# Graph kernel: gather each edge tile once into a ring in the second edge phase, two product buffers in the first

**Profile.** The page is one execution under the profiler, slowest core; times in us unless marked ns, Lnnn a source line. Parts: engine busy times, 40 slices in busy tenths (PEclk is TensorE's granted clock), DMA queues, the critical chain, the costliest instruction groups (busy, mean ns, idle before and its releaser), DMA issues. The chain is left out here.

```text
span 10077.2 us, 145523 instructions
## 1 busy us (share of the span) xinstructions
PE 7342.1 (73%) x33600; PEld 5301.1 (53%) x33600; DVE 5500.7 (55%) x14178; ACT 4407.6 (44%) x12883; POOL 4374.7 (43%) x4446
## 2 busy tenths in 40 slices
PE   3878888888777888336944777777777777759993
PEld 2555555555555556235733544444444544557883
DVE  3467777777777777651134444444444444563332
ACT  1255656655556553223412444444444444422220
POOL 2045555555555552151044555555555555340004
PEclk6988989988889889658976676666777677659997
DMA  4455555555555554444344333333333333335555
GB/s 144 157 153 150 156 150 154 153 150 148 149 150 152 151 149 123 147 142 126 120 153 151 82 80 79 79 79 79 81 81 79 79 80 80 77 118 171 177 178 160
DMA packets 814111, 1276.28 MB, mean 127 GB/s; under 512 B 274566, under 2 KB 585110, under 8 KB 812734
## 3 DMA queue, kind: packets, MB, share of 16 engines
q0 software_dynamic: 272448, 833.22, 30.3%
q1 hardware_dynamic: 540755, 432.95, 14.3%
HBM read 1070.02 MB, written 211.92 MB: 127 GB/s over the span
## 5 line engine op out<-in xcount | busy, mean ns | idle before, releaser
L694 POOL DMA_INDIRECT att_kv<-kv,att_idx x1872 | 1859.9, 994 | 1887.9 <-issue 1449.9
L694 POOL DMA_INDIRECT gat_att_vst<-ft,gat_att_idx x1872 | 1799.0, 961 | 1513.7 <-DVE gat_att_score L955 876.3
L772 PE MATMUL gat_att_pag<-gat_att_msg,gat_att_S 128*128 128x260 f32 x3744 | 1474.8, 534 | 71.2 <-issue 64.0
L730 PE MATMUL att_pqd<-sum_acc,att_ST 128*128 x3744 | 1120.5, 427 | 362.4 <-ACT att_ST L816 265.5
L772 PE MATMUL att_pag<-att_msg,att_S 128*128 128x264 f32 x3744 | 1162.5, 437 | 92.7 <-DVE att_msg L977 46.5
L772 PEld LDWEIGHTS gat_att_pag<-gat_att_msg,gat_att_S 128*128 128x128 f32 x3744 | 908.5, 269 | 374.1 <-issue 216.4
L730 PEld LDWEIGHTS att_pqd<-sum_acc,att_ST 128*128 128x128 f32 x3744 | 761.9, 212 | 571.8 <-issue 451.3
L816 ACT CAST gat_att_ST<-gat_att_pST 128x256 bf16<-128x256 f32 x936 | 348.4, 372 | 1527.4 <-remote 765.5
L1003 DVE TENSOR_TENSOR sum_acc<-sum_acc,gat_att_pag 128x260 f32 x936 | 395.0, 422 | 1025.5 <-remote 583.0
L772 PEld LDWEIGHTS att_pag<-att_msg,att_S 128*128 128x128 f32 x3744 | 691.0, 205 | 388.3 <-issue 174.1
L816 ACT COPY att_ST<-att_pST 128x256 f32<-128x256 f32 x936 | 346.6, 370 | 1211.8 <-DMA kv<-qkv_row 572.1
(11 more groups left out here) (475 smaller groups left out, 12002.8 us busy)
## 6 DMA issues: line engine op xcount, KB each, us to landing
sexp_w<-in_L_ffn_w_dram SPq DMA_DIRECT2D x112, 1024.0 KB
att_kv<-kv,att_idx POOLq DMA_INDIRECT x1872
gat_att_vst<-ft,gat_att_idx POOLq DMA_INDIRECT x1872
top_row<-tok SPq DMA_DIRECT2D x106, 256.0 KB
ytok<-top_y SPq DMA_DIRECT2D x106, 256.0 KB
kv<-qkv_row SPq DMA_DIRECT2D x50, 520.0 KB
sexp_row<-stok SPq DMA_DIRECT2D x56, 260.0 KB
sy<-sexp_y SPq DMA_DIRECT2D x56, 256.0 KB
```

The costliest lines, as they stand in the source:

```text
L694: pool.indirect_dma_start(row, None, rows_t, IndirectOffsetOnAxis(ap=idx[:, k, 2 * p + i:2 * p + i + 1], axis=0)).then_inc(s_g[p % R], 16)
L730: t = pe.matmul(pqd[p % 2][:, i * D:i * D + D], lhs, acc[:, bass.ds(b + 1, 1), 0:D], start=True, stop=True)
L772: t = pe.matmul(pag[p % 2][:, 0:AW], S[:, gs % RG, 2 * p + i, :], msg[:, p % 2, i, :], start=(i == 0), stop=(i == 1))
```

**Timings so far.**

- time, median of 3 runs: 10075.04 us (10069.9 to 10100.33)
- profiled execution: 10078.91 us, its span 10077.2 us
- TensorE matmuls (PE): 7342.1 us, 73%
- VectorE (DVE): 5500.7 us, 55%
- ScalarE (ACT): 4407.6 us, 44%
- GpSimd (POOL): 4374.7 us, 43%
- mean granted TensorE clock: 0.796
- DMA, mean over the span: 127 GB/s

**Task.**

```python
# N = 12500 nodes, E = 212500 edges sorted by dst, D = 256
# first edge phase (8 heads of 32)
q, k, v = (x @ WQ), (x @ WK), (x @ WV)
score = einsum('ehd,ehd->eh', q[dst], k[src]) / sqrt(32)
alpha = softmax of score over the edges of one dst
out   = segment_sum(alpha[..., None] * v[src], dst)
...
# second edge phase (4 heads of 64)
ft = (feat @ W).reshape(n, 4, 64)
e  = e_src[src] + e_dst[dst]
e  = where(e >= 0, e, 0.2 * e)
a  = softmax of e over the edges of one dst, times dist
out = segment_sum(ft[src] * a, dst)
```

**Modification.** In the second edge phase GpSimd no longer gathers for each slot. It walks the 840 pairs of edge tiles once, in order, into a ring of 24 pairs (`vst`), and starts a pair when the message of the last slot that reads the pair 24 places before it is done, a count that `prepare_edges` works out (`free`) and GpSimd loads into a register. It announces a pair (`s_here`) three pairs later. VectorE loads from two lists (`ring`) the place of a slot's pair and the count to wait for, and loads the place again ahead of the message (`back`). In the first edge phase the product buffer `prod` becomes two, used in turn. `prepare_edges` makes the lists and an index list by tile (`srcN`).

```diff
+                    if b < NT // TN:
+                        sp.dma_start(dr["srcN"][:, b * TN:b * TN + TN], tnat[:, s, 0:TN]).then_inc(s_st[s], 16)
+                    if b == 2:
+                        sp.wait_ge(s_ring, 1)
+                        sp.dma_start(dr["ring"].rearrange("(a c) n -> a c n", a=1), ring[:, :, :]).then_inc(s_copy, 16)
+                        sp.dma_start(dr["free"], free[:, :]).then_inc(s_copy, 16)
...
+                own(v.tensor_scalar(free[:, :], last[:, :], 7, None, ALU.logical_shift_right))
+                own(v.tensor_scalar(free[:, :], free[:, :], float(NBLK - 1), 1.0, ALU.min, ALU.add))
+                own(v.tensor_tensor(free[:, :], free[:, :], islot[0:1, 0:NT // 2], ALU.add))
...
+    RP, BEHIND = VR * GP, 3
...
-        idx = m.sb("idx", [P, RG, G], I32)
+        idx = m.sb("idx", [P, NT] if gat else [P, RG, G], I32)
+        ring = m.sb("ring", [1, RG, 2, GP], I32) if gat else None
+        back = m.sb("back", [1, KR, GP], I32) if gat else None
+        free = m.sb("free", [1, NT // 2], I32) if gat else None
...
-        vst = m.sb("vst", [P, VR, G, VW])
+        vst = m.sb("vst", [P, VR * G, VW])
         kv = None if gat else m.sb("kv", [P, R, 2, RW])
-        prod = None if gat else m.sb("prod", [P, 2 * D])
+        prod = None if gat else m.sb("prod", [P, 2, 2 * D])
...
-                    sp.dma_start(idx[:, k, :], dr["srcT"][:, t]).then_inc(s_fl[k], 16)
+                    if gat:
+                        sp.dma_start(ring[:, k, :, :], dr["ring"][:, bass.ds(g * GP, GP)].rearrange(
+                            "(a c) n -> a c n", a=1)).then_inc(s_fl[k], 16)
+                    else:
+                        sp.dma_start(idx[:, k, :], dr["srcT"][:, t]).then_inc(s_fl[k], 16)
...
+                        sp.dma_start(back[:, k, :], dr["ring"][0:1, bass.ds(g * GP, GP)]).then_inc(s_cl[k], 16)
...
+                    sp.dma_start(idx[:, :], dr["srcN"]).then_inc(s_once, 16)
+                    sp.dma_start(free[:, :], dr["free"]).then_inc(s_once, 16)
...
-                        if gat:
-                            wait(pool, s_front, T - GP + 1)
-                        else:
-                            wait(pool, s_front, T - R + 1)
-                            wait(pool, s_v, T - R + 1)
+                        wait(pool, s_front, T - R + 1)
+                        wait(pool, s_v, T - R + 1)
...
+                def gather_tiles():
+                    pool.wait_ge(s_once, 32)
+                    pool.sem_inc(s_go, 1)
+                    done = None
+                    for t in range(NT // 2 + BEHIND):
+                        if t < NT // 2:
+                            if t >= RP:
+                                f = t - RP
+                                if f % 4 == 0:
+                                    done = nc.values_load_multi_w_load_instructions(
+                                        free[0:1, f:f + 4], engines=[POOL_ENG], min_val=1, max_val=NS)[1]
+                                pool.wait_ge(s_msg, done[f % 4])
+                                pool.sem_inc(s_go, 1)
+                            for i in range(2):
+                                pool.indirect_dma_start(vst[:, t % RP * 2 + i, :], None, rows_t, IndirectOffsetOnAxis(
+                                    ap=idx[:, 2 * t + i:2 * t + i + 1], axis=0)).then_inc(s_g[t % R], 16)
+                        if t >= BEHIND:
+                            pool.wait_ge(s_g[(t - BEHIND) % R], ((t - BEHIND) // R + 1) * 32)
+                            pool.sem_inc(s_here, 1)
+
+                if gat:
+                    gather_tiles()
+                else:
+                    run(pool, gather_slots)
...
+                place = [None, None]
+
                 def products(g, gs, p):
                     T, b = g * GP + p, gs % 2
-                    v.wait_ge(s_g[p % R], arrived(g, p, R))
+                    if gat:
+                        if p == 0:
+                            v.wait_ge(s_fl[gs % RG], use(g, gs) * 48)
+                            v.sem_inc(s_go, 1)
+                        if p % 2 == 0:
+                            place[0] = nc.values_load_multi_w_load_instructions(
+                                ring[0:1, gs % RG, 0, p:p + 2], engines=[DVE_ENG], min_val=0, max_val=RP - 1,
+                                skip_runtime_bounds_check_because="pair modulo RP by prepare_edges")[1]
+                            place[1] = nc.values_load_multi_w_load_instructions(
+                                ring[0:1, gs % RG, 1, p:p + 2], engines=[DVE_ENG], min_val=1, max_val=NT // 2)[1]
+                        v.wait_ge(s_here, place[1][p % 2])
+                    else:
+                        v.wait_ge(s_g[p % R], arrived(g, p, R))
                     v.wait_ge(s_qd, T + 1)
                     if gat:
                         v.tensor_tensor(score[:, b, :, 2 * p:2 * p + 2].rearrange("p h i -> p i h"),
-                                        vst[:, gs % VR, 2 * p:2 * p + 2, D:D + H],
+                                        vst[:, bass.ds(place[0][p % 2] * 2, 2), D:D + H],
                                         pqd[p % 2][:, 0:2 * H].rearrange("p (i h) -> p i h", i=2),
                                         ALU.add).then_inc(s_front, 1)
                     else:
-                        wait(v, s_score, T)
-                        v.tensor_tensor(prod[:, :].rearrange("p (i d) -> p i d", i=2), kv[:, p % R, :, 0:D],
+                        wait(v, s_score, T - 1)
+                        v.tensor_tensor(prod[:, p % 2, :].rearrange("p (i d) -> p i d", i=2), kv[:, p % R, :, 0:D],
                                         pqd[p % 2][:, :].rearrange("p (i d) -> p i d", i=2),
                                         ALU.mult).then_inc(s_front, 1)
 
                 def reduce(g, gs, p):
                     v.wait_ge(s_front, g * GP + p + 1)
                     v.tensor_reduce(score[:, gs % 2, :, 2 * p:2 * p + 2].rearrange("p h i -> p i h"),
-                                    prod[:, :].rearrange("p (i h o) -> p i h o", i=2, h=H),
+                                    prod[:, p % 2, :].rearrange("p (i h o) -> p i h o", i=2, h=H),
                                     AX.X, ALU.add).then_inc(s_score, 1)
 
-                def message(g, gs, p):
+                behind = [None]
+
+                def message(g, gs, p, fresh):
 
                     T = g * GP + p
                     if p == 0:
                         v.wait_ge(s_alpha if gat else s_ca, g + 1)
+                    if gat:
+                        if p % 2 == 0 or fresh:
+                            first = p - p % 2
+                            v.sem_inc(s_go, 1)
+                            behind[0] = nc.values_load_multi_w_load_instructions(
+                                back[0:1, gs % KR, first:first + 2], engines=[DVE_ENG], min_val=0, max_val=RP - 1,
+                                skip_runtime_bounds_check_because="pair modulo RP by prepare_edges")[1]
+                        rows = bass.ds(behind[0][p % 2] * 2, 2)
+                    else:
+                        rows = slice(gs % VR * G + 2 * p, gs % VR * G + 2 * p + 2)
                     wait(v, s_agg, T - 1)
                     v.tensor_tensor(msg[:, p % 2, :, 0:H * VH].rearrange("p i (h o) -> p i h o", h=H),
-                                    vst[:, gs % VR, 2 * p:2 * p + 2, 0:H * VH].rearrange("p i (h o) -> p i h o", h=H),
+                                    vst[:, rows, 0:H * VH].rearrange("p i (h o) -> p i h o", h=H),
                                     alpha[:, gs % 2, :, 2 * p:2 * p + 2].rearrange("p h i -> p i h").unsqueeze(
...
```

More of the change, by code:

```diff
@@ L14 @@
 BF16 = mybir.dt.bfloat16
-SP_ENG, PE_ENG, ACT_ENG, DVE_ENG = (mybir.EngineType.SP, mybir.EngineType.PE, mybir.EngineType.Activation,
-                                    mybir.EngineType.DVE)
+SP_ENG, PE_ENG, ACT_ENG, DVE_ENG, POOL_ENG = (mybir.EngineType.SP, mybir.EngineType.PE, mybir.EngineType.Activation,
+                                              mybir.EngineType.DVE, mybir.EngineType.Pool)
 P = 128
@@ L78, in prepare_edges @@
 def prepare_edges(nc, c, x, src, dst, dist, dr):
-    NPAD, Q4, S4 = NE - E, NT // 8, NS // 4
+    NPAD, Q4, S4, TN = NE - E, NT // 8, NS // 4, 120
     (s_fill, s_copy, s_pad, s_last, s_own, s_lastf, s_wide, s_Z, s_cnt, s_rows, s_t, s_n0, s_n1, s_f, s_rel,
-     s_mask0, s_mask1, s_turn, s_out0, s_out1, s_st0, s_st1, s_ends, s_endw, s_fin, s_fl, s_flw) = sems(
+     s_mask0, s_mask1, s_turn, s_out0, s_out1, s_st0, s_st1, s_ends, s_endw, s_fin, s_fl, s_flw, s_nat, s_ring) = sems(
         nc, "prep", "filled", "x_copied", "padded", "last_loaded", "dve", "last_float", "last_wide", "passed",
         "block_sums", "rows", "tiles", "gathered0", "gathered1", "floats", "rel", "masks0", "masks1", "turned",
-        "copied0", "copied1", "stored0", "stored1", "ends", "ends_written", "ends_loaded", "flags", "flags_written")
```

(59 more changed lines are left out.)

13 lines of the change are left out of this document (7 added, 6 removed).

**Effect.** Run time went up by 2.7%.

The kernel after takes 10369.5 us (median of 8 runs, 10338.7 to 10376.2); the kernel before, run beside it, 10086.2 us. The ratio is 1.0272, 95% interval 1.0254 to 1.0289: 2.7% slower, where 0.5% faster was forecast.

The account below looks back on a forecast made before the run. It took TensorE to set the second edge phase's pace, and VectorE, with TensorE nearly as full, to set the first's only partly. From 10075 us, - 80 (product buffers) + 25 (loads) + 5 (preparation) gave 10025 us, range 9860 to 10190.

Parts of the forecast that it names:

- The new register loads are mostly absorbed, 0.03 us a pair, 25 us.: Second edge phase: VectorE, only 46% busy, absorbs most of three new register loads a pair; 25 us more, an estimate.
- The strongest contrary case: Second edge phase: loads between score and message delay TensorE's aggregation, 0.25 us a pair, 230 us; 10255 us; slower 0.31.
- GpSimd's time is spare, so the gathers bring nothing.: Second edge phase: 192 fewer gathers save 244 us of GpSimd's own spare time; TensorE sets the pace, so no gain.
- The second product buffer wins 0.19 us a pair, of which somewhat under half counts: 80 us.: First edge phase: two buffers end the product's 0.19 us wait for a reduction; 178 us at most, 80 us less taken.
- The preparation: 5 us.: Preparation of the edges: some fifteen small operations and a store are added, costing 5 us.

**Why the prediction was wrong.**

**The main cause.** The kernel lost 2.7% (10369.5 us instead of 10086.2, where 10025 was forecast for it) because two things in the second edge phase delay the steps of VectorE and TensorE, either of which is enough for 2%: register loads of 1.5 us in front of every second score, and gathers that start behind a message instead of behind a score. With VectorE's three loads alone (one gather per slot, started behind a score, as before) the kernel took 10188.6 us against 9995.1, ratio 1.020; with the ring alone (one gather per slot, no loads) 10206.8 us, ratio 1.021. They do not add up: together, in the kernel after, 1.027. With the ring, no loads and the gathers behind a score again the ratio was 1.001.

**"The new register loads are mostly absorbed, 0.03 us a pair, 25 us."** This step failed by its size. Alone they cost 193 us, 0.21 us a pair. The prediction had the number of loads too high: it says three a pair, and as one load takes the values of two pairs they are three in two pairs. They last 2.0 us with the assertion of the count's range, and that price the prediction did not work out. It counted VectorE's idle share (46% busy) as room for them. But three in four of the loads begin within 0.1 us after the start of VectorE's last instruction ahead of them, so the time that this instruction spends waiting hides nothing, and only 0.31 us of the 1.48 us in front of a score lie under work. The loads of the two places alone (0.53 us before a score, 0.53 us before a message) cost next to nothing (ratio 1.0001), the count with its assertion alone (0.96 us) 0.55%, all three (1.48 us before a score) 2.0%. So there was room for about half a microsecond per two scores, and the count's load with its assertion went past it. The strongest contrary case (loads delay TensorE's sums of the messages, 0.25 us a pair, 230 us, 10255 us in all) had the loads right and nearly their size: with the loads alone TensorE waits 101 us in a thousand for messages, against next to none before. It missed the whole by 115 us, as the gathers stood in it at nothing too. TensorE's clock with the loads alone was 0.70, as before.

**"GpSimd's time is spare, so the gathers bring nothing."** This step failed as well: the term was put at nothing and is worth 2%. That fewer gathers save nothing fits: GpSimd went from 549 to 473 us busy in a thousand, and the time did not fall. What was left out is that the change also moves the gathers, since it frees them by a message and not by a score. An engine that is idle 45% of its time was taken to have no say in the pace. With straight code, ring and announcements kept, and the wait put back to the score, the kernel took 10015.8 us (ratio 1.001); with announcements taken out and the message kept, 10219.0 us (1.021). With gathers behind the message but 8 pairs ahead, as before, it took 10193.6 us (1.018), and behind a score 9 pairs ahead 9998.4 us (0.999). So it is neither distance nor announcements, nor the straight code, but what a gather starts behind, and with it the moment in the step.

**"The second product buffer wins 0.19 us a pair, of which somewhat under half counts: 80 us."** The gap closed as read, from 0.79 to 0.60 us between a reduction and the next product, but the kernel with this part alone won 14 us (ratio 0.9986, interval 0.9976 to 0.9996). The quickest steps fell from 2.40 to 2.21 us and the rest of the saved time became waiting, as VectorE did not set the pace. That TensorE, 81% busy, and the pauses set it is argued, not shown. The share that counts was taken as 0.45 and was 14 / 178 = 0.08.

**"The preparation: 5 us."** The stretch up to the first product grew by 9 us. Right in kind and small, though there is more of it than the one store that was counted: the index list by tile takes a store, a transpose and two copies in each of 14 steps.

**What stays open.** How the start of a gather reaches the other engines is not shown. In a step that grew, the score and the turned one-hots waited some 4 us for signals of TensorE whose matmuls are recorded as over; with the ring alone the idle time before scores that is ended by a signal the profile ties to no instruction ("remote") was 137 us in a thousand, against 53 before. Why these signals come late, then and in the kernel before, no run tells. Pauses in which all three engines stand still are no measure of the loss: over the looped part of the second phase (pairs 64 to 928) they take 197 us before and 270 us with the ring alone, but 184 us with the ring and no announcements, which is as slow, and 281 us with the loads of the places alone, which is not slower. Nor is it shown why the two causes together cost less than their sum. In the kernel after, TensorE's granted clock fell from 0.70 to 0.66 in 6500 to 7500 us and it is busy 2.75 us a pair instead of 2.60, which makes some 140 us over 936 pairs (an estimate); with the ring alone it is 2.60 at 0.73. How much of that is in the loss, and whether it is cause or consequence, no run separates. The kernel after also makes fewer gathers than either run, and no run took that part by itself.

**What to carry to other kernels.**

A register load is work of the issuing engine: price it by its record, and add up those that stand in one place ahead of a short operation. What hides it is the length of what the engine is doing then, not its idle share. When a change swaps the event that frees a buffer, ask what else the old event timed: an engine with 45% idle time made the kernel 2% slower by beginning its work elsewhere in the step. Put the old wait back by itself before looking for a cost in the new code.

**What the runs showed of the hardware.**

- A load of two values into VectorE's registers took 528 to 535 ns at the median, while the loads of four block numbers took 349 ns in the same phase; why the smaller load takes longer no run shows. A count's range assertion added 190 + 23 ns for each value.
- Pauses of 1.5 us and more in which TensorE, VectorE and ScalarE all stand still take 197 us of the looped part of the second phase of the kernel before and 270 us with the ring alone. In the pauses about 6.3 packets of gathers are under way in both, against 4.4 to 4.6 on average over the phase; of packets that bring instructions there are no more than elsewhere (under 0.1).
- A higher clock did not mean a faster kernel: with the ring alone the granted clock in 6500 to 7500 us was 0.73 and 272 pairs passed, before it was 0.70 and 287.
